# Copying the row of softmax shifts one block earlier on VectorE, in an attention and mixture-of-experts kernel

## The chip, the cores and the metric

The kernel runs on one core of one Trainium2 chip. The metric is the device time of one execution in microseconds (us), as the median of several runs. TensorE, VectorE, ScalarE, GpSimd and SyncE are written PE, DVE, ACT, POOL and SP, as the profile does.

## The reference

The input `x` has 8 batches of 1024 tokens with 128 features, in float32. Every token is layer-normed (`xn`); attention with 8 heads of 64 and a top-2 mixture of 8 experts both read `xn`, and the output joins them:

```python
qk = x @ W_qk + b_qk                                  # q and k interleaved in the last axis
sim = jnp.einsum('bihd,bjhd->bhij', q, k) * scale
attn = jax.nn.softmax(sim, axis=-1)
o = jnp.einsum('bhij,bjhd->bihd', attn, v).reshape(b, s, V_DIM)
y = _layernorm(o @ W_out + b_out, ln_gamma, ln_beta)
s = (y + x) * RSQRT2
...
topv, topi = jax.lax.top_k(xt @ Wg.T, 2)              # experts: silu(g) * v, then W3, mixed by softmax(topv)
...
x = x + s * _silu(moe)
```

The change touches the attention only. Its softmax subtracts from each query's scores a shift, the negated maximum of a first, coarser set of scores of that query.

## The kernel before

The program has stages behind one another: layer norm and routing, attention (about 143 to 1585 us of the profiled execution), the experts, and the final mix. In the attention stage every engine runs through the same order: 8 batches `b`; in each 4 pairs of heads `p`; in each pair 8 blocks `t` (`NBLK = 8`). Block `t` of pair `p` handles two steps, `s = 16p + 2t` and `s + 1`; a step is one tile of 128 keys against 512 queries for both heads of the pair. Steps 0 to 7 of a pair are the first half of the queries (half `u = 2p`), steps 8 to 15 the second (`u = 2p + 1`). The first batch and the last are written out, the six between are a loop.

What PE issues in block `t`, in this order (it executes its queue in order):

- `max_scores(pa, ma)` (L926): the coarse scores of 128 queries against 512 keys into the PSUM tile `mxb`, for a later pair. There are 16 of them per pair, `m = 0..15`, and `maxima(p, t)` gives which two belong to a block: `m = 2t + 4` and `2t + 5` of pair `p + 1`, past 15 of pair `p + 2` from 0 on. So `m = 14, 15` of pair `p + 1` are in block 5, `m = 0, 1` of pair `p + 2` in block 6, `m = 2, 3` in block 7. There is one `mxb`: each waits until DVE has reduced the one before (`mx_free`).
- `scores(s)`: eight matmuls into `st[:, s % 2]` (L976, and L978, which adds the shifts `mT`).
- in block 7 a wait for `mt_free`, the copy that is moved; then `scores(s + 1)`, into `st[:, 1]`.
- `max_scores(pb, mb)`, then `times_v` for the two steps of the block before (L992).
- in block 6, `SHIFT_AT`: wait until both exponentials of the block are done, then `shift` (L932): transpose `mneg`, the negated maxima of pair `p + 1`, into the corner `st[0:16, 1, 1, 0:P]` of the odd steps' scores. In blocks 1 and 5 instead: the same wait, then `denominators` (L962), which also writes into `st[:, 1]`.
- at most blocks one more group into the tile `aux`: the projections of pair `p + 2` in blocks 2 to 5 (L916), and in blocks 0, 1, 6, 7 a group of the values V (L946), of the transposed input (L938), or of the output projection of the batch before (`OUT_AT`, L955, pair 0 in batches 1 to 7).

The others follow. ACT takes the exponential of each step (L756, `probs`), copies `ov` (`copy_ov`, L763) in blocks 0 and 4 and the sums (L769) in blocks 1 and 5. POOL adds up the `probs` of each half, seven additions (L714), between which it scatters rows of the next batch (L678) and multiplies the finished half by its reciprocals (`divide`, L690). `copy_ov` for half `u` waits for the `divide` of half `u - 1`, and stands in ACT's queue ahead of the exponentials of the following block.

DVE reduces each `mxb` (L813, `maximum`); with `m = 15` also `mneg` (L818). It also takes the low parts of the projections (L804), the output groups with their statistics (L836, L840, `out_group`), and the reciprocals of the sums in quarters (L854, `invert`): by `INVERT_AT` quarters 0 and 1 in block 6, 2 and 3 in block 7 for a pair's first half. A reciprocal of a block stands in front of its second maximum, the other behind it. `shift_row` (L825) copies the transposed shifts from the corner of `st` to `mrow`; SP then sends `mrow` to `mT` with two DMAs (L614), which the first scores of the next pair wait for (`m_moved`).

Of the kernel before, what the change touches and what calls it, by code (L numbers as in the profile page):

```python
# [22 lines left out]
SHIFT_AT = 6  # L23
# [6 lines left out]
def build(nc, x, W_qk, b_qk, W_v, b_v, W_out, b_out, gamma, beta, Wg, W1, b1, W2, b2, W3, b3, out):  # L30
# [23 lines left out]
    with ExitStack() as whole:  # L54
# [459 lines left out]
        with ExitStack() as b_:  # L514
# [86 lines left out]
            def maxima(p, t):  # L601

                at = [2 * t + 4, 2 * t + 5]
                return [(p + 1, m) if m < 16 else (p + 2, m - 16) for m in at]

            def known(last, pp):
                return not last or pp < NPAIR
# [192 lines left out]
            def _(dve):  # L800
                def proj_lo(b, pp, c, src):
                    w, cols = of_chunk(c)
                    dve.wait_ge(pj_hi, b * 16 + (4 * pp + c + 1))
                    nc.vector.scalar_tensor_tensor(out=(ql, kl)[w][:, pp % NPAIR, cols], in0=src,  # L804
                                                   scalar=bqk[:, pp % NPAIR, w:w + 1],
                                                   in1=(qh, kh)[w][:, pp % NPAIR, cols].bitcast(F32),
                                                   op0=ALU.add, op1=ALU.subtract).then_inc(pj_free, 1)

                def maximum(b, pp, m):
                    dve.wait_ge(mx_done, b * 64 + (16 * pp + m + 1))  # L810
                    if m == 0 and not (isinstance(b, int) and b == 0 and pp == 0):
                        dve.wait_ge(mneg_done, b * NPAIR + pp)
                    nc.vector.tensor_reduce(mx[:, :, m // 2, m % 2], mxb[:, :, :], AX.X, ALU.max).then_inc(mx_free, 1)  # L813
                    if m == 15:
                        dve.wait_ge(mx_free, b * 64 + (16 * pp + 16))
                        if not (isinstance(b, int) and b == 0 and pp == 0):
                            dve.wait_ge(mt_done, b * NPAIR + pp)
                        nc.vector.tensor_reduce(mneg[:, :], mx[:, :, :, :].rearrange("p j i k -> p (j i) k"), AX.X, ALU.max,  # L818
                                                negate=True).then_inc(mneg_done, 1)

                def shift_row(b, pp):
                    dve.wait_ge(mt_done, b * NPAIR + (pp + 1))
                    if not (isinstance(b, int) and b == 0 and pp == 0):
                        dve.wait_ge(m_moved, b * 128 + 32 * pp)
                    nc.vector.tensor_copy(mrow[:, :], st[0:2 * NKT, 1, 1, 0:P]).then_inc(mt_free, 1)  # L825

                def xt_lo_part(nb, q, src):
                    dve.wait_ge(xt_hid, nb * 2 + (q + 1))
                    nc.vector.tensor_tensor(xt_lo[:, half(q)], src, xt_hi[:, half(q)].bitcast(F32),
                                            ALU.subtract).then_inc(xt_free, 1)  # L830

                def out_group(b, g, src):
                    dve.wait_ge(out_done, b * 4 + (g + 1))
                    if g == 0:
                        dve.wait_ge(y8_free, b * 16 + 16)
                    nc.vector.tensor_tensor(y8[:, 2 * g:2 * g + 2, :], src.rearrange("p (i d) -> p i d", i=2),  # L836
                                            bout_rows[:, :].unsqueeze(1).broadcast_to([P, 2, D]), ALU.add).then_inc(out_free, 1)
                    dve.wait_ge(out_free, b * 4 + (g + 1))
                    for i in (2 * g, 2 * g + 1):
                        last = nc.vector.bn_stats(stats8[:, i, :], y8[:, i, :])  # L840
                    if g == 3:
                        last.then_inc(stat_done, 1)
                        dve.wait_ge(stat_done, b * 2 + 1)
                        nc.vector.memset(wait_holder_b[:, :], 0.0)
                        for i in range(NKT):
                            last = nc.vector.bn_aggr(mv8[:, i, :], stats8[:, i, :])
                        last.then_inc(stat_done, 1)
                        dve.wait_ge(stat_done, b * 2 + 2)
                        nc.vector.tensor_copy(y_mean[:, dyn(b * NKT, NKT), :], mv8[:, :, :])

                def invert(b, u, quarter):
                    cols = slice(quarter * P, (quarter + 1) * P)
                    dve.wait_ge(sum_free, b * 8 + (u + 1))
                    nc.vector.reciprocal(rsum[:, cols], rsum[:, cols]).then_inc(rec_done, 1)  # L854
# [15 lines left out]
                def one(b, first, last):  # L870
                    for p in range(NPAIR):
                        for t in range(NBLK):
                            (pa, ma), (pb, mb) = maxima(p, t)
                            before = (p, t - 1) if t else (p - 1, NBLK - 1)
                            if known(last, pa):
                                maximum(b, pa, ma)
                            if 0 <= t - 1 - PROJ_AT < 4 and known(last, p + 2):
                                proj_lo(b, p + 2, t - 1 - PROJ_AT, aux[:, :])
                            if before in XT_AT and not last:
                                xt_lo_part(b + 1, XT_AT[before], aux[:, :])  # L880
                            if before in OUT_AT and not first:
                                out_group(b - 1, OUT_AT[before], aux[:, 0:2 * D])
                            if t - 1 == SHIFT_AT and known(last, p + 1):
                                shift_row(b, p + 1)
                            u = 2 * p if t >= 4 else 2 * p - 1
                            quarters = INVERT_AT.get(t, ()) if not (first and u < 0) else ()
                            for q in quarters[:1]:
                                invert(b, u, q) if u >= 0 else invert(b - 1, 7, q)
                            if known(last, pb):
                                maximum(b, pb, mb)  # L890
                            for q in quarters[1:]:
                                invert(b, u, q) if u >= 0 else invert(b - 1, 7, q)
                batches(dve, one)
                for quarter in range(4):
                    invert(NB - 1, 7, quarter)
# [631 lines left out]
```

## Time and profile before

| | |
|---|---|
| median of 3 runs | 1971.28 us (1969.21 to 1971.61) |
| profiled execution, its own time | 1971.34 us |
| its span, first to last instruction | 1969.4 us |
| PE busy | 1762.6 us, 90% |
| POOL busy | 1497.5 us, 76% |
| DVE busy | 1269.6 us, 64% |
| ACT busy | 928.8 us, 47% |
| mean granted PE clock | 0.956 |

Busy shares are means over all stages. Matmuls are pipelined, so the interval between starts of successive matmuls tells more than their durations, which overlap; a label "x2" marks two that run side by side. PEld is PE's loading of weights, which runs ahead of the matmuls. In the timeline rows the bracket at the end gives how long the engine sat idle before the instruction and what ended that.

### The profile page before, as it was taken

Reading aid. Unit: us, or ns where it says so; the run is one execution under the profiler, and the core shown is the slowest. Engines: PE = TensorE matmul, PEld = TensorE weight load, DVE = VectorE, ACT = ScalarE, POOL = GpSimd, SP = SyncE. Lnnn points to the kernel's source line nnn. Section 1 sums busy time; section 2 is a strip of 40 time slices with the busy share of each in tenths; the row PEclk is TensorE's granted clock in tenths of the full one; section 3 lists DMA queues with packets and bytes.
Section 4 is the critical chain, followed back from the end, with each engine's and each line's share of the span. In section 5 each row is a group of like instructions: output and inputs, shape, how many; then the busy total and the mean of one; then the engine's idle time right before and its main releaser. Section 6 shows DMA issues by size and latency. Waiting matters only on the chain. (4 is left out here: it accounts for less than half of the span.)

```text
span 1969.4 us, 35153 instructions
## 1 busy us (share of the span) xinstructions
PE 1762.6 (90%) x10549; PEld 1056.5 (54%) x10550; DVE 1269.6 (64%) x2059; ACT 928.8 (47%) x1480; POOL 1497.5 (76%) x904
## 2 busy tenths in 40 slices
PE   6669999999999999999999999999999958888840
PEld 6535555555555555555555555555555447777730
DVE  6665666666666666666666666666667236666658
ACT  4314554455445445544554444455445425555544
POOL 2148997898889879978997898789878935666643
PEclk9659999999999999999999999999999979999975
DMA  9110000000000000000000000000000023333346
GB/s 270 37 41 7 9 9 12 20 9 6 15 20 11 13 16 11 9 12 19 10 7 13 20 10 15 5 20 9 2 12 1 1 61 112 112 112 112 108 119 185
DMA packets 119907, 78.37 MB, mean 40 GB/s; under 512 B 10954, under 2 KB 113762, under 8 KB 119538
## 3 DMA queue, kind: packets, MB, share of 16 engines
q1 hardware_dynamic: 99760, 50.87, 9.4%
q0 software_dynamic: 8704, 17.91, 2.7%
q10 hardware_dynamic: 11332, 7.97, 1.3%
q8 instruction: 86, 1.41, 0.3%
q14 instruction: 25, 0.20, 0.0%
HBM read 44.37 MB, written 32.09 MB: 39 GB/s over the span
## 5 line engine op out<-in xcount | busy, mean ns | idle before, releaser
L714 POOL TENSOR_TENSOR psum<-psum,probs 128x1024 f32<-128x1024 f32 x384 | 913.1, 2378 | 135.3 <-ACT probs L756 114.2
L813 DVE TENSOR_REDUCE mx<-mxb 128x2 f32<-128x1024 f32 x512 | 622.8, 1216 | 475.0 <-PE mxb L926 474.9
L756 ACT ACTIVATE probs<-st 128x1024 f32<-128x1024 f32 x512 | 500.2, 1023 | 342.3 <-PE st L978 333.0
L992 PE MATMUL ov<-probs,V 128*64 128x512 f32 x2048 | 496.3, 605 | 2.9 <-ACT o_raw L763 2.9
L854 DVE RECIPROCAL rsum<-rsum 128x128 f32<-128x128 f32 x256 | 239.1, 938 | 41.6 <-ACT rsum L769 41.6
L926 PE MATMUL mxb<-kh,qh 64*128 64x512 f32 x1024 | 235.3, 455 | 22.0 <-DVE mx L813 18.0
L992 PEld LDWEIGHTS ov<-probs,V 128*64 128x64 f32 x2048 | 124.4, 136 | 240.5 <-issue 215.5
L976 PE MATMUL st<-qh,kh 64*128 64x512 f32 x1024 | 207.4, 400 | 23.6 <-DVE mrow L825 23.6
L1206 POOL DMA_INDIRECT y_scratch<-ys,xs x136 | 132.5, 974 | 123.2 <-DVE ys L1366 98.0
L976 PE MATMUL st<-qh,kl 64*128 64x512 f32 x1024 | 202.8, 391 | 0.0
L978 PE MATMUL st<-mT,ones_k 64*128 64x512 f32 x1024 | 202.3, 390 | 0.0
L976 PE MATMUL st<-ql,kh 64*128 64x512 f32 x1024 | 201.7, 389 | 0.0
L714 POOL TENSOR_TENSOR psum<-probs 128x1024 f32<-128x1024 f32 x64 | 152.4, 2381 | 28.3 <-ACT probs L756 26.9
L926 PEld LDWEIGHTS mxb<-kh,qh 64*128 64x128 f32 x1024 | 98.5, 188 | 111.3 <-issue 57.8
L678 POOL DMA_INDIRECT slot_scratch<-xb,slot_now x128 | 127.7, 997 | 28.2 <-issue 16.6
L976 PEld LDWEIGHTS st<-qh,kh 64*128 64x128 f32 x1024 | 97.2, 186 | 54.7 <-DVE mrow L825 36.5
L976 PEld LDWEIGHTS st<-ql,kh 64*128 64x128 f32 x1024 | 97.3, 185 | 21.3
L978 PEld LDWEIGHTS st<-mT,ones_k 64*128 64x128 f32 x1024 | 97.1, 185 | 21.5
L976 PEld LDWEIGHTS st<-qh,kl 64*128 64x128 f32 x1024 | 97.3, 185 | 19.7
L1350 DVE SCALAR_TENSOR_TENSOR gated<-th,gv 128x256 f32<-128x256 f32 x136 | 57.1, 420 | 73.3 <-ACT th L1296 70.7
L1241 PE MATMUL gv<-b,ones_r 128*128 x136 | 66.8, 491 | 34.2 <-issue 15.3
L1296 ACT ACTIVATE th<-gv 128x256 f32<-128x256 f32 x136 | 52.0, 382 | 95.7 <-PE gv L1244 95.7
(214 smaller groups left out, 2364.9 us busy)
## 6 DMA issues: line engine op xcount, KB each, us to landing
xs<-slot_scratch SPq DMA_DIRECT2D x136, 64.5 KB, 1.8
r<-y_scratch SPq DMA_DIRECT2D x32, 256.0 KB, 3.3
xin<-in_L_attn_x SPq DMA_DIRECT2D x8, 512.0 KB, 5.1
xn_scratch<-xnorm ACTq DMA_DIRECT2D x8, 512.0 KB, 5.7
xb<-xn_scratch SPq DMA_DIRECT2D x8, 512.0 KB, 4.1
att_scratch<-y SPq DMA_DIRECT2D x8, 512.0 KB, 3.2
yq<-att_scratch SPq DMA_DIRECT2D x16, 256.0 KB, 3.0
xnq<-xn_scratch SPq DMA_DIRECT2D x16, 256.0 KB, 3.4
```

Source lines behind the costliest of these rows:

```text
L678: pool.indirect_dma_start(slot_dram[:, :], bass.IndirectOffsetOnAxis(slot_now[:, c, i:i + 1], 0), xb[:, i, :], None).then_inc(scattered, 16)
L714: nc.gpsimd.tensor_tensor(psum8[:, u % 2, :], a0, probs[:, (8 * u + kt) % NP, :], ALU.add).then_inc(acc_done, 1)
L756: nc.scalar.activation(probs[:, s % NP, :], st[:, s % 2, :, :], ACT.Exp, scale=SCALE).then_inc(exp_done, 1)
L813: nc.vector.tensor_reduce(mx[:, :, m // 2, m % 2], mxb[:, :, :], AX.X, ALU.max).then_inc(mx_free, 1)
L854: nc.vector.reciprocal(rsum[:, cols], rsum[:, cols]).then_inc(rec_done, 1)
L926: last = pe.matmul(mxb[:, j, :], qh[head(j), pp % NPAIR, i * P:(i + 1) * P], kh[head(j), pp % NPAIR, half(kk)], start=True, stop=True)
L976: pe.matmul(st[:, s % 2, j, :], w[head(j), p, keys], m[head(j), p, qs], start=(k == 0), stop=False)
L978: last = pe.matmul(st[:, s % 2, j, :], ones_k[head(j), :], mT[head(j), p % 2, qs], start=False, stop=True)
L992: last = pe.matmul(ov[head(j), :], V[:, kt, c0:c0 + DH], probs[:, s % NP, half(j)], start=(kt == 0), stop=(kt == NKT - 1))
L1206: pool.indirect_dma_start(y_dram[:, :], bass.IndirectOffsetOnAxis(xs[:, k, D:ROW].bitcast(U32), 0), ys[:, k, :], None).then_inc(ys_out[k], 16)
L1241: pe.matmul(o, ones_r[:, :], b12[:, bass.ds(e, 1), :], start=True, stop=False)
L1350: nc.vector.scalar_tensor_tensor(out=gated[:, k % 2, :], in0=th[:, k % 2, :], scalar=1.0, in1=gv[:, k % 2, 0:F], op0=ALU.add, op1=ALU.mult ...
```

## The change

`shift_row(b, p + 1)` moves on DVE from block 7 (behind the block's first maximum, behind any `proj_lo`, `xt_lo_part` or `out_group`, in front of its reciprocals and second maximum) to block 6, behind the block's second maximum and in front of its second reciprocal. The instructions and their number are the same; PE, ACT, POOL and SP keep their order.

```diff
                             if before in OUT_AT and not first:
                                 out_group(b - 1, OUT_AT[before], aux[:, 0:2 * D])
-                            if t - 1 == SHIFT_AT and known(last, p + 1):
-                                shift_row(b, p + 1)
                             u = 2 * p if t >= 4 else 2 * p - 1
                             quarters = INVERT_AT.get(t, ()) if not (first and u < 0) else ()
                             for q in quarters[:1]:
                                 invert(b, u, q) if u >= 0 else invert(b - 1, 7, q)
                             if known(last, pb):
                                 maximum(b, pb, mb)
+                            if t == SHIFT_AT and known(last, p + 1):
+                                shift_row(b, p + 1)
                             for q in quarters[1:]:
                                 invert(b, u, q) if u >= 0 else invert(b - 1, 7, q)
```

## Rows read from the trace of the kernel before

**Rows 1.** Stretches: bounds, length, busy PE, PEld, DVE, ACT, POOL, granted clock, DMA.

```profile
680.80:863.30 182.50, 178.57 (x1102) 97.84 (x1101) 121.51 (x144) 88.58 (x106) 159.76 (x84) 1.00 0.04 13
779.20:822.50 43.30, 42.72 (x265) 23.11 (x265) 29.93 (x32) 22.68 (x28) 41.73 (x24) 1.00 0.03 10
```

**Rows 2.** View of the tile mrow: its copy, and who waited (us, times).

```profile
L825 DVE CAST mrow<-st x32: 260/267/280, 133.6 to 1536.7; 16x128 fp32r<-16x128 f32 x32
...
  PE st L976: 23.6, 30
```

**Rows 3.** Timeline, batch 2, pair 2: end of block 6, blocks 7 and 0.

```profile
629.69 0.28 PE L932 MATMUL st<-ident,mneg 128*16 128x128 f32 x1
629.70 0.94 DVE L854 RECIPROCAL rsum<-rsum 128x128 f32<-128x128 f32 x1
...
630.95 0.39 PE L976 MATMUL st<-qh,kh 64*128 64x512 f32 x2
631.15 1.23 DVE L813 TENSOR_REDUCE mx<-mxb 128x2 f32<-128x1024 f32 x1 [0.52 <-PE mxb L926]
...
632.30 0.27 DVE L825 CAST mrow<-st 16x128 fp32r<-16x128 f32 x1
...
632.62 0.50 PE L976 MATMUL st<-qh,kh 64*128 64x512 f32 x2 [0.58 <-DVE mrow L825]
...
633.67 0.40 PE L926 MATMUL mxb<-kh,qh 64*128 64x512 f32 x2
...
637.10 0.40 PE L976 MATMUL st<-qh,kh 64*128 64x512 f32 x2
...
638.92 0.39 PE L926 MATMUL mxb<-kh,qh 64*128 64x512 f32 x2
```

**Rows 4.** Timeline, batch 3, pair 0, block 7.

```profile
722.67 0.39 PE L976 MATMUL st<-qh,kh 64*128 64x512 f32 x2
...
724.02 0.41 DVE L836 TENSOR_TENSOR y<-aux,bout_rows 128x256 f32<-128x256 f32 x1
...
726.22 0.40 PE L926 MATMUL mxb<-kh,qh 64*128 64x512 f32 x2
```

**Rows 5.** Timeline, batch 4, pair 3: end of block 6, block 7.

```profile
1039.16 0.28 PE L932 MATMUL st<-ident,mneg 128*16 128x128 f32 x1
...
1039.70 0.39 PE L976 MATMUL st<-qh,kh 64*128 64x512 f32 x2
...
1040.01 1.17 DVE L813 TENSOR_REDUCE mx<-mxb 128x2 f32<-128x1024 f32 x1
...
1042.44 0.40 PE L926 MATMUL mxb<-kh,qh 64*128 64x512 f32 x2
```

**Rows 6.** Timeline, batch 7, pair 2, where no maximum stands ahead of the copy.

```profile
1536.36 0.28 PE L932 MATMUL st<-ident,mneg 128*16 128x128 f32 x1
...
1536.67 0.28 DVE L825 CAST mrow<-st 16x128 fp32r<-16x128 f32 x1 [1.71 <-PE st L932]
1536.88 1.74 DVE L854 RECIPROCAL rsum<-rsum 128x128 f32<-128x128 f32 x2
```

**Rows 7.** Timeline, batch 3, pair 2: blocks 0 and 1, then 4 and 5.

```profile
780.55 0.60 ACT L763 ACTIVATE o_raw<-ov 128x512 f32<-128x512 f32 x1 [2.01 <-POOL oT L690]
...
781.54 1.94 ACT L756 ACTIVATE probs<-st 128x1024 f32<-128x1024 f32 x2
...
784.25 0.60 PE L962 MATMUL st<-psum,ones 128*64 128x512 f32 x2
...
803.25 1.94 ACT L756 ACTIVATE probs<-st 128x1024 f32<-128x1024 f32 x2
...
805.80 1.03 PE L962 MATMUL st<-psum,ones 128*64 128x512 f32 x4
```

**Rows 8.** Timeline, batch 0, pair 2, block 5.

```profile
257.66 1.94 ACT L756 ACTIVATE probs<-st 128x1024 f32<-128x1024 f32 x2
...
259.65 1.08 PE L962 MATMUL st<-psum,ones 128*64 128x512 f32 x4
```

## Prediction

> **What bounds the kernel now.** I read the stretches first. Over one batch of the attention stage PE is busy 178.6 of 182.5 us at the full clock of 2.4 GHz (granted 1.00) [rows 1]. So PE's queue sets the pace there, and only what shortens PE's queue or fills its holes counts. The second number to see is POOL's: 159.8 of 182.5 us over the batch, but 41.7 of 43.3 us in the stretch 779.2 to 822.5, which is pair 2 and the end of pair 1. On average POOL has room; there it has none.
>
> Then I looked for PE's holes. The view of the tile `mrow` says that PE's score matmuls stood idle for this copy 30 times, 23.6 us in all [rows 2]. 32 copies are made; the first lies ahead of the pairs, the last is a case of its own (below). The other 30 are block 7 of every other pair whose successor exists.
>
> The timeline shows what is in the hole. In block 7 PE issues the first step's scores at 630.95, and then cannot write into `st[:, 1]` until DVE has copied the corner away. DVE reduces the maximum first (631.15 to about 632.3), and only then copies (632.30). PE resumes at 632.62 and reaches the next coarse scores at 633.67, which is 2.72 us after 630.95. In block 0, with nothing to wait for, the same distance is 637.10 to 638.92, 1.82 us [rows 3]. I cost the hole by these starts: 2.72 - 1.82 = **0.90 us**. The idle column shows 0.58 us here, because the model leaves out the time in which the pipe drains and fills again (0.50 us for the first matmul behind the hole, 0.39 for one in a full stream).
>
> **The change, part by part.**
>
> *Where the copy lands.* Batch 7, pair 2 shows the copy with nothing in front of it: transpose at 1536.36, copy at 1536.67, the reciprocal behind it at 1536.88 [rows 6]. So it starts 0.31 us behind the transpose and holds DVE for 0.21 us. In rows 3 the copy would start at 630.00, the reciprocal at 630.21. The reciprocal takes the DVE for about 0.85 us (in rows 5 the maximum follows at 1040.01 on a reciprocal that, as in rows 3, starts with the transpose, 1039.16), so the next maximum may start at 631.06. It starts at 631.15 today, because its scores come only then [rows 3]: no delay. It ends near 632.4, and PE, without the hole, wants to write the next `mxb` at 633.67 - 0.90 = 632.77. Nothing is late, and the whole 0.90 us comes back. This is pair 1 in batches 1 to 7 and pair 2 in batches 1 to 6: 13 x 0.90 = **11.7 us**. Pair 2 of batch 7 has its copy at once already: nothing.
>
> *Pair 0, batches 1 to 7.* There an output group (724.02, with two statistics behind it) also stands ahead of the copy. First scores at 722.67, next coarse scores at 726.22: 3.55 us [rows 4], against 1.82 a hole of 1.73 us. In block 6 no output group precedes the copy's new place, and the 16 output matmuls that PE issues behind the transpose give DVE about 2 us for copy and reciprocal. 7 x 1.73 = **12.1 us**.
>
> *Pair 3, batches 1 to 6.* Block 6 has no group for `aux`, so PE goes from the transpose straight on. First scores 1039.70, next coarse scores 1042.44 [rows 5]: hole 2.74 - 1.82 = 0.92 us. The maximum starts at 1040.01 today; now it would start at 1039.16 + 0.31 + 0.21 + 0.85 = 1040.53 and end 1.17 us later, at 1041.70. PE wants to overwrite `mxb` at 1042.44 - 0.92 = 1041.52, and can at about 1041.76. So 0.68 us are left: 6 x 0.68 = **4.1 us**. Here the moved wait costs 0.24 us.
>
> *What POOL takes back.* PE comes to the pair's denominators earlier, and these wait for both exponentials of the block; the exponentials stand behind ACT's copy of `ov`, and that waits for POOL's `divide` (780.55, idle 2.01 us for POOL) [rows 7]. Where POOL has no gap, its times don't move when PE gets faster, and PE can win only up to the slack between the end of the exponentials and L962. In pair 2, block 1 the exponentials end at 781.54 + 1.94 = 783.48 and L962 starts at 784.25; less 0.05 us of handing over (259.60 to 259.65 [rows 8]) and 0.06 for a refill, 0.66 us. PE would arrive 0.90 early: 0.24 us is lost. In block 5: 805.19 to 805.80, so 0.51 us of slack for the 0.66 left: 0.15 lost. POOL had a gap ahead of pair 1, so pair 0's gain moves POOL along, and pair 2's own hole comes behind this place, where scatters end and POOL catches up. 6 x 0.39 = **2.3 us** lost. Batch 0 is tighter: exponentials end at 259.60 and L962 starts at 259.65 [rows 8], no slack. What its pairs 0 and 1 gain is lost there; pair 2 (0.90) and pair 3 (0.68, as above) keep theirs: **1.6 us**.
>
> *The rest.* SP's two DMAs for each row start about 2.3 us earlier; their target half of `mT` was last read in the pair before, and on SP only the store of the output group follows, with its own later wait. The copy finds PSUM free, since PE issues the transpose only behind both exponentials. The reciprocals of block 7 come no later than now relative to PE. The experts and the mix behind 1585 us start earlier and are unchanged.
>
> *Sum:* 11.7 + 12.1 + 4.1 - 2.3 + 1.6 = 27.2 us. The profiled execution's own time of 1971.3 us (span 1969.4, the other 1.9 lying around it) equals the median of the runs, so 1971.3 - 27.2 = **1944.1 us**, 1.4% less. A measurement of this kernel can tell about 0.2%, 3.9 us.
>
> *Bounds.* Unseen is how much of POOL's pace reaches PE. Lower end: none; then batch 0 gives 0.68 + 0.90 + 0.90 + 0.68 = 3.2, and the sum is 11.7 + 12.1 + 4.1 + 3.2 = 31.1. Upper end: POOL keeps everything of pairs 1 and 2 in batches 1 to 6 (12 x 0.90 = 10.8) and all but 0.7 of batch 0; the sum is then 17.8. I take the middle way because slack is there in rows 7 and can be read. The new wait on DVE costs between nothing and, if DVE hands over as late everywhere as in pair 3, 0.24 x 20 more = 4.8 us; I take nothing for pairs 0 to 2, since their extra group on PE covers it.
>
> The moved copy now waits at the head of DVE's queue with a reciprocal behind it. Rows 6 show that DVE does stand there: idle 1.71 us until the transpose. The Trainium skill ("PSUM — Partial Sum Buffer", Engine vs sequencer instructions) says that VectorE's queue is strict FIFO, so nothing behind the copy can slip past; the trace agrees. That rule speaks against the change, and is the last rival below.
>
> **The rivals.**
> - *No toll to POOL.* ACT and PE slack absorb all: 1971.3 - 31.1 = 1940.2 us. For it: PE's recorded waits for exponentials are small. Against: ACT waits 2.01 us for POOL [rows 7], and batch 0 has no slack [rows 8].
> - *POOL becomes the bound in pairs 1 and 2.* 1971.3 - 17.8 = 1953.5 us. For it: 41.7 of 43.3 us busy [rows 1]. Against: the slack of 0.5 to 0.7 us has to be used up first.
> - *The hole is refilled.* Another wait was hidden behind the copy (the exponentials, the bank of `st`) and PE stands as long: 1971.3 us. Against: in block 0 the same matmuls run with nothing in between [rows 3].
> - *Slower: DVE blocks itself.* Place: the copy's wait in block 6, with the reciprocal and the maximum of block 7 behind. DVE is free about 0.1 us after the transpose starts, so it waits some 0.2 us. The maximum has 0.1 us to its scores' coming, and its end some 0.3 us to PE's next write. Each further us by which the transpose came behind DVE would cost PE a us in each of 30 pairs. With 1.5 us more it would be 30 x 1.2 = 36 us against 27 gained, 1980 us; it turns to a loss of over 0.2% from about 1.3 us. The only place where DVE waited long for the transpose is the one where it had nothing else to do [rows 6], and PE's order doesn't change, so nothing speaks for this.
>
> **How the numbers follow.** The forecast, with POOL's partial toll, 0.58; no toll 0.14; POOL as the bound 0.16; refilled or a change that does nothing 0.04; slower 0.04; and 0.04 for a shift of the later stages, where the granted clock changes and a different start may cost or bring some 3 us. Likeliest 1944.1. The range takes in both bounds with a little beyond: 1939 to 1954.5. Faster by over 0.2%: 0.92; within: 0.04; slower: 0.04.
>
> **What would show it.** The copy 0.3 us behind the transpose in block 6. "PE st L976" gone from the waiters for `mrow`, from 23.6 us to under 1. Block 7 from first scores to next coarse scores 1.8 us in pairs 0 to 2, some 0.2 more in pair 3, with a small wait of `mxb` for the maximum there. L962 directly behind the exponentials (0.05 us) in pair 2, blocks 1 and 5. The batch from 182.5 to about 178.7 us (1.73 + 0.90 + 0.90 + 0.68 - 0.39 = 3.8 less). I am wrong if block 7's second half still starts late, or if the denominators wait for more than 0.5 us in a pair.

## The result and the profile after

The changed kernel takes 1959.84 us (median of 6 runs, 1956.87 to 1962.35), the kernel before 1971.44 us (6 runs, 1969.21 to 1974.11). The ratio is 0.9943, with a 95% interval of 0.9931 to 0.9954: 11.6 us faster where 27.2 was forecast, and outside the range. The sign and the place were right; three losses at other places were not foreseen.

The copy does what was said. The view of the tile `mrow` in the changed kernel, against [rows 2]: nobody waits for the copy any more, and DVE now waits for the transpose, 12.5 us in 32 waits.

```profile
L825 DVE CAST mrow<-st x32: 278/279/280, 134.3 to 1524.4; 16x128 fp32r<-16x128 f32 x32
...
  PE st L932: 12.5, 32
```

The timeline of batch 2, pair 2, end of block 6 and block 7, answers to [rows 3] (start, duration, engine, instruction, idle before).

```profile
625.88 0.28 PE L932 MATMUL st<-ident,mneg 128*16 128x128 f32 x1
...
626.28 0.28 DVE L825 CAST mrow<-st 16x128 fp32r<-16x128 f32 x1 [0.32 <-PE st L932]
...
626.49 0.93 DVE L854 RECIPROCAL rsum<-rsum 128x128 f32<-128x128 f32 x1
...
627.14 0.39 PE L976 MATMUL st<-qh,kh 64*128 64x512 f32 x2
627.35 1.22 DVE L813 TENSOR_REDUCE mx<-mxb 128x2 f32<-128x1024 f32 x1
...
628.99 0.40 PE L926 MATMUL mxb<-kh,qh 64*128 64x512 f32 x2
```

The copy starts 0.40 us behind the transpose (0.31 was read from [rows 6]), and from the first scores to the next coarse scores it is 628.99 - 627.14 = 1.85 us, against 2.72 before. In pair 0 (batch 3), against [rows 4], the distance is 722.37 - 720.53 = 1.84 us instead of 3.55:

```profile
720.53 0.39 PE L976 MATMUL st<-qh,kh 64*128 64x512 f32 x2
...
722.37 0.39 PE L926 MATMUL mxb<-kh,qh 64*128 64x512 f32 x2
```

POOL's toll in pair 2 is there as well. In batch 3, block 1, against [rows 7], the exponentials end at 777.66 + 1.95 = 779.61 and L962 starts 0.13 us behind them instead of 0.77:

```profile
776.69 0.60 ACT L763 ACTIVATE o_raw<-ov 128x512 f32<-128x512 f32 x1 [2.89 <-POOL oT L690]
...
777.66 1.95 ACT L756 ACTIVATE probs<-st 128x1024 f32<-128x1024 f32 x2
...
779.73 0.20 PEld L962 LDWEIGHTS st<-psum,ones 128*64 128x64 f32 x4 [0.93 <-POOL psum L714]
779.74 1.08 PE L962 MATMUL st<-psum,ones 128*64 128x512 f32 x4
```

(The wait is put down to POOL's addition, but the last one of that half ended at 775.35; it was the exponentials.)

**Where the time went.** I took the start of the first scores of all 256 blocks in both traces and subtracted block by block. The attention stage, from its first block to its last, is 12.8 us shorter:

| part | forecast, us | two traces, us |
|---|---|---|
| pair 0, block 7, batches 1 to 7 | -12.1 | -12.0 |
| pairs 1 and 2, block 7, 13 of them | -11.7 | -11.1 |
| pair 2, blocks 1 and 5, batches 1 to 6 | +2.3 | +2.8 |
| batch 0, its start apart | -1.6 | -1.4 |
| pair 3, block 7, batch 6 | -0.7 | -0.5 |
| pair 3, block 7, batches 1 to 5, where the loop jumps back | -3.4 | **+2.6** |
| first block of batches 3 and 5 | 0 | **+3.1** |
| batch 6, pair 1, block 0 | 0 | **+2.4** |
| first two blocks of the stage | 0 | +1.3 |

The rows above the bold ones came out as forecast within 0.6 us each. The last row is chance of this execution: its clock rose to 2.4 GHz at 151.6 us, in the twelve other traces of this document at 144.5 to 147.3. Small differences make up the rest. A batch of the middle takes 179.9 to 181.5 us, where 178.7 was forecast. The stage also began 0.6 us later in this execution, and behind it some 1 us more was lost, so the span is 11.2 us shorter (1958.2).

*The turn of the loop.* Batch 4, pair 3, end of block 7 and start of batch 5, timeline of the changed kernel against [rows 5]; the second excerpt is the same place in the kernel before:

```profile
1031.92 0.39 PE L976 MATMUL st<-qh,kh 64*128 64x512 f32 x2
...
1032.85 1.15 DVE L813 TENSOR_REDUCE mx<-mxb 128x2 f32<-128x1024 f32 x1
...
1034.06 0.50 PE L926 MATMUL mxb<-kh,qh 64*128 64x512 f32 x2
...
1034.49 1.94 PE L992 MATMUL ov<-probs,V 128*64 128x512 f32 x8
...
1038.14 0.49 PE L926 MATMUL mxb<-kh,qh 64*128 64x512 f32 x2 [1.71 <-issue]
```

```profile
1041.09 0.26 DVE L825 CAST mrow<-st 16x128 fp32r<-16x128 f32 x1
...
1045.67 0.49 PE L926 MATMUL mxb<-kh,qh 64*128 64x512 f32 x2 [0.96 <-issue]
```

PE stands 1.71 us, and no engine is named: "issue" means that it waited for nothing that the profile shows. At the five turns the gap is 1.6 to 2.1 us; before it was 0.6 to 1.0. The longest, ahead of batch 3, is also followed by a drop of the clock to its lower level, 1.2 GHz (in the stretch, 3.4 of the 5.4 us; granted 0.68 on the mean), and so is one of 1.7 us, ahead of batch 5. In the other stretch, behind the turn into batch 4, the clock stays at 2.4 GHz and PE runs 36 matmuls in the time of 28. These are views of stretches (bounds, length, busy us and instructions of PE, PEld, DVE, ACT, POOL, granted clock):

```profile
677.00:682.40 5.40, 5.40 (x28) 3.23 (x26) 2.45 (x2) 2.05 (x2) 2.27 (x3) 0.68 0.02 4
858.20:863.60 5.40, 5.36 (x36) 3.27 (x37) 2.45 (x2) 2.54 (x3) 4.16 (x3) 1.00 0.02 5
```

*A long copy.* Batch 6, pair 1, block 0, DVE and POOL of the changed kernel:

```profile
1270.77 1.27 POOL L690 TENSOR_TENSOR oT<-o_raw,rsum 128x512 f32<-128x512 f32 x1
...
1271.38 3.01 DVE L849 COPY y_mean<-mv 128x16 f32 x1
1272.00 2.35 POOL L714 TENSOR_TENSOR psum<-probs 128x1024 f32<-128x1024 f32 x1
...
1274.31 1.21 DVE L813 TENSOR_REDUCE mx<-mxb 128x2 f32<-128x1024 f32 x1
```

The copy of the means takes 3.01 us and ends with POOL's addition (1274.35). The seven others of this kernel take 0.17, as all eight do before, where POOL's product ended 1.1 us ahead of it in batch 6 and POOL stood idle. In the changed kernel PE stands 2.3 us at this place. With pair 0 faster by 1.7 us, DVE gets there while POOL still works. In batch 6 POOL is also 0.9 us later than in the others, in both kernels, since one of its scatters starts that much later; in batches 1 to 5 only the last 0.1 us of the product overlaps the copy, which still takes 0.17 us.

### The profile page after: what moved, and what is told of

It reads as the page before. It is cut to its first block and busy times, and to the rows that moved or that the text cites. A ratio compares the mean times of both kernels' runs of the same rounds, so it can differ in the third digit from the quotient of the medians.

```text
span 1958.2 us, 35153 instructions
## 1 busy us (share of the span) xinstructions
PE 1762.1 (90%) x10549; PEld 1057.9 (54%) x10550; DVE 1271.6 (65%) x2059; ACT 924.2 (47%) x1480; POOL 1497.0 (76%) x904
## 5 line engine op out<-in xcount | busy, mean ns | idle before, releaser
L763 ACT ACTIVATE o_raw<-ov 128x512 f32<-128x512 f32 x64 | 38.4, 600 | 125.6 <-POOL oT L690 94.9
```

## The experiments

Each was timed in five rounds beside the kernel before, which took 1970.9 us in the first four, 1971.1 in the next four and 1970.8 in the last three. The ratio is not the quotient of the two medians; for early_p3 the two differ, as said there. The changed kernel was not timed again in these rounds, so a difference from its 1959.84 us (runs from 1956.87 to 1962.35) is less sure than the ratios, which stand beside the kernel before.

**1 and 2. Loop written out.** If the turn of the loop is where the gain went, it must come back without a loop, and the kernel before must win only its small gap. Edit, to the kernel before (u_before) and to the changed one (u_after):

```diff
-                with eng.Fori(1, NB - 1) as b:
+                for b in range(1, NB - 1):
                     one(b, False, False)
```

u_before:


> The kernel before, with the six middle batches written out instead of looped. Loop-turn theory: PE needs about 4.2 us from the last semaphore it waited for in a batch to the first matmul of the next one when it has to jump back, and stood idle 0.6 to 1.0 us at each of 5 turns (3.8 us in all); without the loop that idle goes, so about 1967.5 us, 4 us under the kernel before. POOL theory (the lost gain is all POOL's pace): the turn is only where PE waits for something else, so the time stays within 1 us of the kernel before.

u_after:


> The changed kernel, middle batches written out. Loop-turn theory: the idle at 5 turns (1.6 to 2.1 us each, 8.9 us) and the two drops of the clock behind them (1.5 us each) go; by blocks the difference to the written-out kernel before is then 1.7 + 0.85 + 0.4 + 0.55 = 3.5 us in each of 6 batches, 2.6 in the last, 1.4 in the first, 25 us: about 1942 to 1947 us. POOL theory: the difference to the written-out kernel before stays at 11 to 13 us, about 1956 to 1960 us.

Measured: u_before 1966.68 us (ratio 0.9972, 0.9961 to 0.9983), u_after 1946.79 us (0.9872, 0.9857 to 0.9887). Both are as expected. The two now differ by 19.9 us, no longer by 11.6. The theory that POOL's pace took the rest falls: it said 11 to 13 us. The gap is gone, as the timeline of u_after at the same place shows:

```profile
1023.84 1.15 DVE L813 TENSOR_REDUCE mx<-mxb 128x2 f32<-128x1024 f32 x1
...
1025.47 1.94 PE L992 MATMUL ov<-probs,V 128*64 128x512 f32 x8
...
1027.34 0.49 PE L926 MATMUL mxb<-kh,qh 64*128 64x512 f32 x2
```

The last wait of PE's queue in a batch is for DVE: before for the copy, after for the maximum. With the batches written out, the first matmul of the next batch comes 3.28 us behind the end of that instruction in u_before, and 2.36 in u_after; this is just the work that PE has left behind the wait. With the loop it comes 3.94 to 4.32 us behind it in the kernel before and 4.05 to 4.49 in the changed kernel. So in these two kernels the way back takes about 4.2 us from the last wait, whether 3.28 or 2.36 us are queued. The old copy held PE up *ahead* of 0.92 us more of score matmuls, and these covered the way back; the change moves PE's last stop behind them. Counted from the block's first scores the last wait even ends later than before: 1032.85 + 1.15 - 1031.92 = 2.08 us, against 1041.35 - 1039.70 = 1.65. With the same way back behind it, each turn costs 0.43 us more, 2.2 of the 2.6 us measured. The Trainium skill says why a jump costs at all ("Runtime: NRT & Kernel Launch", Instruction fetch mechanics): a taken branch to instructions that are no longer in the engine's small buffer has to fetch them first. The traces agree as far as that the gap is there with the jump and gone without it. That the 4.2 us are this fetch is argued, not shown: writing the batches out takes the loop from every engine, and with it the register arithmetic on `b`, which the profile does not show.

The 19.9 us stay 5 short of the 25 worked out by blocks; in the two traces the attention stage is 17.4 us shorter, 7.6 short. They name it: the long copy (2.3) and a clock drop behind it (1.6) are still in batch 6, a drop in batch 7 costs 1.7, and block 0 of pair 0 is 0.25 longer in seven batches, waiting for POOL.

**3 and 4. One part alone.** Pair 3's block 7 is the one in front of the jump. early_p012 moves the copy in the other three pairs, early_p3 in pair 3 only (there with `p == 3` and `p < 3` exchanged). The edit against the changed kernel:

```diff
+                            if p == 3 and t - 1 == SHIFT_AT and known(last, p + 1):
+                                shift_row(b, p + 1)
...
-                            if t == SHIFT_AT and known(last, p + 1):
+                            if p < 3 and t == SHIFT_AT and known(last, p + 1):
```

early_p012:


> The copy is moved in pairs 0 to 2 only; pair 3, whose block 7 ends with the jump back, keeps the old place. Loop-turn theory: pair 3 loses 0.55 us in batches 0 and 6, but at the 5 turns the gap falls back from 1.6 to 2.1 us to 0.6 to 1.0 us and the clock doesn't drop behind them: 2 to 6 us under the changed kernel, 1954 to 1958 us. POOL theory, or a move that is worth the same wherever it is made: 2 to 4 us over the changed kernel.

early_p3:


> The copy is moved in pair 3 only. Loop-turn theory: 0.55 us gained in batches 0 and 6, and 0.3 to 0.9 us lost at each of 5 turns, with a drop of the clock (1.5 us) behind some: 1 to 5 us slower than the kernel before. Forecast's own account: 7 x 0.68 us gained, 1966.6 us.

Measured: early_p012 1951.50 us (0.9900, 0.9884 to 0.9917), 8 us under the whole change and more than expected; its trace has gaps of 0.5 to 1.0 us at the turns and no clock drop behind them. By blocks the turns give 2.2 us and the clock behind them 3.1, less 1.1 in batches 0 and 6; another 2.1 at the stage's start and 1.7 in batch 7 are the clock at places that the edit doesn't touch. early_p3 has a ratio of 1.0021 (1.0011 to 1.0031), some 4 us slower than the kernel before, as expected; its twelve runs spread from 1970.56 to 1979.38 us, with a median of 1976.76. So in pair 3 the move costs time. Its trace is that of the slowest of the twelve (the edit shifts the lines by two) and shows the turn behind batch 4:

```profile
1044.90 1.94 PE L994 MATMUL ov<-probs,V 128*64 128x512 f32 x8
...
1048.76 0.50 PE L928 MATMUL mxb<-kh,qh 64*128 64x512 f32 x2 [1.93 <-issue]
```

The gaps at its five turns are 1.6 to 2.4 us, and three are followed by a clock drop of 1.4 to 1.6 us each.

**5. The long copy.**

```diff
-                        nc.vector.tensor_copy(y_mean[:, dyn(b * NKT, NKT), :], mv8[:, :, :])
+                        nc.vector.tensor_reduce(y_mean[:, dyn(b * NKT, NKT), :], mv8[:, :, :].unsqueeze(3), AX.X, ALU.max)
```

> The changed kernel with one other edit: the means are moved to y_mean by a VectorE max-reduction over an axis of one element instead of a copy from SBUF to SBUF. In batch 6 the copy took 3.01 us instead of 0.17 and ended with the addition that POOL was running. Port theory (that copy has to wait for POOL wherever POOL runs beneath it; the earlier copy of the shifts moved it there): no such long instruction in batch 6, block 0 of pair 1 back from 7.6 to 5.3 us, 2.3 us less and 1.5 more if the clock then stays up, so 1956 to 1957.5 us. If the long instruction is an accident of fetching or of PSUM, it stays and the time is that of the changed kernel, 1959.8 us.

Measured: 1954.50 us (0.9921, 0.9907 to 0.9934). The instruction no longer stretches, with POOL's product beneath it just the same:

```profile
1268.44 1.27 POOL L690 TENSOR_TENSOR oT<-o_raw,rsum 128x512 f32<-128x512 f32 x1
1269.06 0.17 DVE L849 TENSOR_REDUCE y_mean<-mv 128x16 f32 x1
```

Block 0 of pair 1 in batch 6 is 2.37 us shorter, as expected. The rest of the 5.3 us is not this edit's: by the trace 1.9 us at the stage's start and 1.7 in batch 7 are the clock, and the interval of the ratio just overlaps that of the changed kernel. It is the trace that shows what the edit is worth. The long copy came again, with 3.0 or 3.1 us in batch 6, in every profile with pair 0 moved and the copy left (u_after, early_p012, and two below), and in none of u_before and early_p3: it is a consequence of the change, not an accident. The Trainium skill ("SBUF — State Buffer", Who interferes with whom) says that VectorE and GpSimd share a pair of ports which a copy of this kind can take and a reduction doesn't, and that whoever comes second waits for the whole instruction. The trace agrees as far as that the copy waits and the reduction doesn't. But the copy waited for two of POOL's instructions, the second of which starts 0.62 us behind the copy's own start, and five copies that start 0.1 us before the end of the first are not held.

**6. POOL's toll.** Scatters spread over more halves.

```diff
+SCATTER_AT = {1: (3, 5, 7), 2: (3, 7), 3: (3, 7), 4: (3, 7), 5: (3, 7), 6: (3, 5, 7), 7: (3, 7)}
...
-                            if u >= 1 and kt in (3, 5, 7) and q < 2 * NKT and not last:
+                            if kt in SCATTER_AT.get(u, ()) and not last:
```

> The changed kernel with the 16 scatters of a batch spread over halves 1 to 7 (3, 2, 2, 2, 2, 3, 2) instead of three in each of halves 1 to 5 and one in the sixth. POOL-toll theory as forecast (0.45 us in each of 6 batches and some 1.5 us in the first): blocks 1 and 5 of pair 2 back to 5.80 and 6.11 us, 3 to 4 us less in all, 1956 to 1957 us. If POOL's pace had eaten the larger part of the missing 15 us: 8 us less or more.

Measured: 1950.84 us (0.9905, 0.9890 to 0.9920), 9.0 less than the changed kernel. The trace gives 0.28 + 0.19 us back in pair 2 in each of batches 1 to 6, 2.8 us, and 1.4 in the same pair of batch 0: the toll had the size of the forecast, 4.2 us with batch 0. The remainder is not the toll: the clock stays up behind the turns and rises earlier at the start (4.5), and the turns are 2.0 us shorter together. Why they are is open. Against this stand 1.0 and 1.1 us more in block 0 of pair 0 in batches 1 and 7, and a clock drop of 1.6 us behind the long copy.

**7 and 8. All together.** To these two edits a third is added: in pair 3 the second reciprocal of block 6 goes behind the first maximum of block 7, so that PE passes its last wait earlier.

```diff
                             if known(last, pa):
                                 maximum(b, pa, ma)
+                            if p == 3 and t == SHIFT_AT + 1:
+                                invert(b, 2 * p, 1)
...
-                            for q in quarters[1:]:
+                            for q in quarters[1:] if (p, t) != (3, SHIFT_AT) else ():
```

> The changed kernel, looped, with three edits: the reduction for y_mean, the spread scatters, and in pair 3 the second reciprocal of block 6 put behind the first maximum of block 7. The last one lets PE pass its last wait 0.5 us earlier. Loop-turn theory (4.2 us from the last wait to the first matmul of the next batch): 0.5 us less at each of 5 turns and 0.25 in batches 0 and 6, and a smaller chance that the clock drops behind a turn. Sum with the two other edits: 1950 to 1953 us. If the turn is a fixed idle time instead, the last edit brings only the 0.25 us a batch, 1.8 us in all.

> The same three edits with the middle batches written out. Nothing of the four losses is left: loop turn, clock drops behind it, POOL's toll, the long copy. From 1946.8 us of the written-out changed kernel, less 2.3 to 3.9 (long copy and clock), 4 (toll with the first batch) and 1.8 (pair 3): 1937 to 1939.5 us.

Measured: all_looped 1946.58 us (0.9874, 0.9858 to 0.9890), all_unrolled 1946.09 us (0.9873, 0.9858 to 0.9888). The first is better than expected, the second misses by 7 us, and the trace says why: the scatters in the last half delay POOL's last product, and block 0 of pair 0 waits for it. Timeline of all_unrolled (lines shifted by one to three):

```profile
1032.23 1.27 POOL L691 TENSOR_TENSOR oT<-o_raw,rsum 128x512 f32<-128x512 f32 x1
...
1033.65 2.02 PE L958 MATMUL aux<-wout,oT 128*128 128x128 f32 x16 [1.35 <-POOL oT L691]
```

That block is 1.1 us longer than in u_after in each of seven batches. With the loop, the way back covers most of it.

**9. The third edit alone**, on the changed kernel:


> The changed kernel, looped, with the last of the three edits alone: in pair 3 the second reciprocal of block 6 stands behind the first maximum of block 7. Loop-turn theory: PE passes its last wait 0.5 us earlier and starts the next batch 0.5 us earlier at 5 turns, and the clock drops less often behind them: 2.5 to 5 us less, 1955 to 1957.5 us. A fixed idle at the turn: at most 0.1 us a batch, 1959 us.

Measured: 1950.91 us (0.9902, 0.9887 to 0.9918), 8.9 us less from moving one reciprocal, and more than expected. By blocks the turns are 4.3 us shorter together, where five times 0.5 would be 2.5; the clock never drops behind a turn (3.1 us); and it rises earlier at the start (1.8, chance). In batches 0 and 6, where PE doesn't jump, the same edit brings 0.1 and 0.2 us, against 0.5 to 1.3 at the turns, so a fixed idle time does not fit. One caution: in experiment 6 the turns came out 0.4 us shorter each with the order of PE and DVE untouched, so not all of the 4.3 us can be put down to the earlier wait; experiments 1 to 4 carry more of the case.

**10 and 11. The best versions**: scatters 3, 3, 2, 2, 3, 3 in halves 1 to 6 and none in the last.

best_looped:


> As all_looped, but with no scatter in the last half: 3, 3, 2, 2, 3, 3 in halves 1 to 6. Spreading into half 7 delayed POOL's last products and block 0 of pair 0 behind them by 1.1 us where the loop turn did not cover it. Theory: that is back, and POOL's toll in pair 2 stays away since halves 3 and 4 have two scatters: 2 to 4 us under all_looped, 1943 to 1945 us. If the 1.1 us comes from something else it stays, 1946.5 us.

best_unrolled:


> The same with the middle batches written out: 7 x 1.1 us under all_unrolled, 1938 to 1940 us. If the 1.1 us comes from something else: 1946 us.

Measured: best_looped 1942.83 us (0.9857, 0.9842 to 0.9872), best_unrolled **1939.40 us** (0.9843, 0.9829 to 0.9856), the first 0.2 us below what was expected, the second as expected. In best_unrolled, at the place of the last timeline, PE waits 0.32 us for POOL and no longer 1.35. It is 1.6% under the kernel before and 20 us under the change as made; its batches of the middle take 177.75 us each, against 182.5.

## Why the prediction was wrong

- *What bounds the kernel, and the hole of 0.90 us:* right. The distance between starts gave the size; by the idle column (0.58) it would have come out a third too small. Pairs 1 and 2 gained 0.84 to 0.87 each.
- *Pair 0, 1.73 us:* right, 1.72 in every one of seven.
- *Pair 3, "6 x 0.68 = 4.1 us":* this is the step that failed. The stall behind the maximum was foreseen (0.24, measured 0.32: 1034.06 - 1031.92 = 2.14 against 1.82 us), and in batches 0 and 6 the block gained 0.5. But I treated batches 1 to 5 as equal to them. The idle time at the jump was in the trace before, as an "issue" gap ahead of the next batch, and the prediction has no term for it, as if it were fixed. It is a remainder: some 4.2 us of way back less the work queued behind PE's last wait. The change took 0.92 us off that cover, so the hole was refilled there, and overfilled, since the wait for the maximum ends 0.43 us later in the block than the wait for the copy did. That is 6.0 us off at five turns; experiments 1 to 4 and 9 show it.
- *"The experts and the mix ... are unchanged", clock at 3 us in all:* the clock was looked for only behind 1585 us. Longer gaps at the turns let it drop inside the stage, 3.1 us in this profile; experiments 3 and 9 bring the gaps down and the drops with them.
- *Pair 0 again:* the prediction does not ask who meets whom when DVE comes 1.7 us earlier. The copy of the means then lies on POOL's product, 2.4 us; experiment 5 shows it.
- *POOL's toll, 2.3 us and batch 0:* right (2.8, and 1.4 kept where 1.6 was forecast), though L962 comes 0.13 us behind the exponentials, not 0.05. The rival "POOL becomes the bound", 1953.5 us, lies nearer to the result by number, but experiments 2 and 6 show that its mechanism did not hold.
- *The rival "the hole is refilled"* was given 0.04 and looked for in the same block. It came true at 5 of the 30 holes, not in the same block but at the jump behind it.
- *The slower rival:* DVE does wait at the head of its queue, 0.4 us a time, and nothing came late from it in pairs 0 to 2.

## What to carry to other kernels

A gap that no engine is named for, at a loop's jump, need not be a constant. Here what covered it was the work queued behind the last wait, so an edit that moves the last wait towards the jump pays there what it gains elsewhere. Price an earlier instruction also by what then meets whom: here a copy of 0.17 us became one of 3.01 by landing on POOL. And where an edit is repeated by a written-out pattern, check for each instance what stands next to it; here leaving out the instances in pair 3 took 8 us off, about half of it by the traces at the turns and the clock behind them.

## What was not expected of the hardware

- From the end of the last instruction that PE waited for to its first matmul behind a loop's jump it takes 3.65 to 4.86 us in all looped profiles here, mostly 4.0 to 4.3. What moves it inside these bounds is not settled.
- The granted clock fell to 1.2 GHz behind gaps of PE of 1.7 to 2.4 us, but not behind all of them: it stayed up behind one of 1.98 us in early_p3, and behind the 2.3 us at the long copy in the changed kernel, where in u_after it fell. At turns with gaps of up to 1.66 us it stayed up. A drop costs 1.4 to 1.6 us in the first block of a batch.
- A DVE copy from SBUF to SBUF of 16 elements a partition took 3.01 us with two POOL instructions beneath it; the same move as a reduction took 0.17.
